# The first product of the last network as three products of high and low halves, its norm's factor and offset in the weights and bias, and the places of all steps redrawn

## The edit

The float32 weights fc1 are multiplied by the norm's factor (row by row) and kept as a high and a low half; the norm's offset times the unscaled weights (four products of one column each) is added to the bias. The transposed rows go out of PSUM as a high half on ScalarE and a low half on VectorE, and each of the four chunks of the product becomes three products. Two small tiles of constants move to shared space. The table of places is new for nearly all steps.

```diff
--- before.py
+++ after.py
@@ -72,22 +72,21 @@
 
 
 STEPS_AT = {
-    "pe": {"attend": (0, 2, 4, 5, 9, 13, 20, 21, 22, 25, 27, 28, 29, 31, 32), "feed": (4, 5, 17), "turn": (2,),
-           "route": (4, 6, 17, 19, 21, 27, 28, 28), "later_consts": (3, 26), "first_route": (7, 11, 23, 23, 26, 26, 26, 26),
-           "first_consts": (16, 16), "last_attend": (0, 0, 0, 0, 3, 3, 4, 19, 24, 24, 28, 29, 29, 30, 30),
-           "last_feed": (24, 29, 32)},
-    "dve": {"attend": (0, 0, 0, 3, 6, 6, 9, 13, 14, 15, 18, 18, 21, 23, 26, 31, 32), "feed": (0, 1, 16), "turn": (0,),
-            "route": (0, 4, 5, 8, 11, 16, 17, 17, 17, 19, 21, 21, 30, 30), "later_consts": (3, 15), "split_later": (7, 12),
-            "first_route": (0, 0, 0, 0, 1, 15, 15, 15, 15, 15, 15, 20, 32, 32), "first_consts": (0, 0),
-            "split_first": (24, 26), "last_attend": (0, 0, 1, 6, 6, 6, 6, 8, 8, 24, 24, 24, 27, 30, 31, 32, 32),
-            "last_feed": (26, 28, 32)},
-    "act": {"attend": (1, 2, 4, 13, 13, 19, 21, 23, 24, 24, 24, 29, 31), "feed": (4, 4), "turn": (1,),
-            "route": (0, 4, 15, 22, 22, 23, 23, 26, 29, 30), "later_consts": (13, 13), "split_later": (4, 12),
-            "first_route": (0, 1, 12, 12, 21, 24, 24, 24, 27, 27), "first_consts": (0, 1), "split_first": (16, 23),
-            "last_attend": (0, 0, 0, 0, 5, 17, 17, 27, 30, 30, 30, 30, 32), "last_feed": (31, 32)},
-    "pool": {"attend": (9, 26, 26), "feed": (23,), "turn": (2, 22), "route": (11, 22), "later_consts": (5, 29),
-             "first_route": (0, 14), "first_consts": (0,), "last_attend": (5, 14, 14), "last_feed": (11,)},
-    "sp": {"feed": (10,), "route": (28,), "first_route": (22,), "last_feed": (26,)},
+    "pe": {"attend": (0, 2, 3, 5, 9, 13, 20, 21, 21, 25, 27, 28, 29, 31, 32), "feed": (4, 6, 18), "turn": (2,),
+           "route": (4, 4, 17, 19, 21, 27, 28, 28), "later_consts": (5, 20, 28), "first_route": (3, 4, 9, 20, 22, 22, 22, 23),
+           "first_consts": (5, 5), "last_attend": (10, 10, 11, 11, 11, 11, 11, 23, 23, 23, 26, 26, 27, 31, 32),
+           "last_feed": (20, 30, 32)},
+    "dve": {"attend": (0, 0, 0, 3, 3, 3, 9, 12, 13, 15, 19, 20, 22, 27, 30, 31, 32), "feed": (1, 2, 16), "turn": (0,),
+            "route": (1, 3, 3, 4, 11, 17, 17, 19, 21, 21, 23, 27, 30, 30), "later_consts": (13, 27), "split_later": (4, 16),
+            "first_route": (0, 0, 0, 0, 1, 5, 6, 6, 6, 6, 7, 7, 22, 22), "first_consts": (0, 3), "split_first": (18, 18),
+            "last_attend": (2, 3, 3, 3, 3, 3, 4, 11, 12, 14, 27, 30, 31, 31, 31, 31, 31), "last_feed": (23, 30, 32)},
+    "act": {"attend": (1, 2, 4, 12, 12, 19, 19, 20, 22, 24, 24, 31, 32), "feed": (3, 4, 4), "turn": (1,),
+            "route": (1, 5, 12, 20, 21, 21, 23, 26, 31, 31), "later_consts": (13, 32), "split_later": (4, 11),
+            "first_route": (0, 1, 15, 15, 15, 17, 17, 23, 23, 23), "first_consts": (0, 5), "split_first": (15, 16),
+            "last_attend": (0, 6, 6, 6, 6, 6, 6, 11, 20, 20, 24, 27, 32), "last_feed": (18, 31, 32)},
+    "pool": {"attend": (0, 10, 18), "feed": (0,), "turn": (4, 5), "route": (3, 5), "later_consts": (3, 21),
+             "first_route": (1, 21), "first_consts": (2,), "last_attend": (0, 14, 14), "last_feed": (7,)},
+    "sp": {"feed": (19,), "route": (28,), "first_route": (23,), "last_feed": (32,)},
 }
 
 
@@ -164,8 +163,9 @@
         PT = exps[:, T * H * S:].rearrange("p (j c q) -> p j c q", j=T, c=HP)
         KM, fc1_q, fc2_q, fc1_s, fc2_s = places("KM", GB * HP * S, ((HID,), mybir.dt.int32), ((HC, D), mybir.dt.int32),
                                                 ((HID,), fp32), ((HC, D), fp32))
+        fc1_raw = fc1_s
         KM = KM[:, :].rearrange("p (b c k) -> p b c k", b=GB, c=HP)
-        Dm, w_rows, slot_rows, slot_sq = places("Dm", T * H * S, ((4, D), fp32), ((4, D), fp32), ((4, D), fp32))
+        Dm, w_rows, slot_rows, slot_sq, m1_in, vec_rows = places("Dm", T * H * S, ((4, D), fp32), ((4, D), fp32), ((4, D), fp32), ((MH, 3), fp32), ((128,), fp32))
         Dm = Dm[:, :].rearrange("p (j h k) -> p j h k", j=T, h=H)
 
 
@@ -176,7 +176,6 @@
         decayT = sb("decayT", 128)
         power = sb("power", 2 * T)
         half_power = sb("half_power", 4)
-        vec_rows = sb("vec_rows", 128)
         vecs = sb("vecs", NVEC)
         g12 = sb("g12", 1)
         slot_n = sb("slot_n", 4)
@@ -189,14 +188,14 @@
         wv_half = sb("wv_half", 2, HP, DK)
         bv_row = sb("bv_row", D)
         bo_all = sb("bo_all", D)
-        m1_in = sb("m1_in", MH, 3)
         m1_row = sb("m1_row", MH)
         m1_half = sb("m1_half", 2, 3, MH)
         m2_rows = ctx.enter_context(nc.sbuf_tensor("m2_rows", [MH, 2, MH], fp32))
         m2_half = sb("m2_half", 2, MH)
         m3_half = sb("m3_half", 2, 64)
         b3_all = sb("b3_all", 1)
-        fc1 = sb("fc1", HID)
+        fc1_hi, fc1_lo = split("fc1", HID)
+        fc1_b = sb("fc1_b", HC)
         fc2 = sb("fc2", HC, D)
         fb2_half = sb("fb2_half", D)
 
@@ -268,7 +267,7 @@
         y3 = sb("y3", T, D)
         h3 = sb("h3", T, D)
         acc = sb("acc", T, D)
-        h3T = sb("h3T", TOK)
+        h3T_hi, h3T_lo = split("h3T", TOK)
         uT = sb("uT", HC, TOK)
         res = sb("res", T, D)
 
@@ -322,7 +321,7 @@
             S_up Dm0_ready Dm1_ready e1_ready e2_ready stats_ready hid1_up hid1_ready hid2_up hid2_ready t_up zt_ready
             inv_t_ready Dt_ready P_ready PT_up PT_dve PT_act av_up ao_ready aoT_up aoT_ready o_up x3_ready
             a_pow_asked a_pow_ready attend_step f_pow_asked f_pow_ready
-            h3_ready y3_ready h3T_up h3T_ready u_up u_ready z_up acc_step acc_ready res_ready out_done""".split()
+            h3_ready y3_ready h3T_up h3T_hi_ready h3T_lo_ready fc1_ready fc1_b_up u_up u_ready z_up acc_step acc_ready res_ready out_done""".split()
         s = {n: ctx.enter_context(nc.semaphore(n)) for n in names}
         block = ctx.enter_context(nc.Block())
         VECS, MATS, CASTS = 11, 7, 7
@@ -550,6 +549,11 @@
                 pe.wait_ge(s["mats_in"], 16 * MATS)
                 transposes(at[0], w_rows, "w_up", 4)
                 pe.transpose(mix[:, 0:MH], m2_rows[:, :, :].rearrange("p a m -> p (a m)"), ident[0:MH, 0:MH]).then_inc(s["w_up"], 1)
+                yield
+                pe.wait_ge(s["fc1_ready"], 1)
+                for c in range(HC):
+                    ins = pe.matmul(mix[:, c:c + 1], fc1_raw[:, 128 * c:128 * c + 128], vecs[:, C_LB:C_LB + 1], start=True, stop=True)
+                ins.then_inc(s["fc1_b_up"], 1)
                 yield
                 pe.wait_ge(s["later_consts"], 1)
                 yield
@@ -790,10 +794,10 @@
                     pe.wait_ge(s["V_ready"], nth(g + 1, T, T))
                 transposes(b0, h3, "h3T_up")
                 yield
-                pe.wait_ge(s["h3T_ready"], nth(g, 1, 1))
+                pe.wait_ge(s["h3T_lo_ready"], nth(g, 1, 1))
                 for c in range(HC):
-                    ins = pe.matmul((b0, b1)[c // 2][:, TOK * (c % 2):TOK * (c % 2) + TOK], fc1[:, 128 * c:128 * c + 128], h3T[:, :],
-                                    start=True, stop=True)
+                    k = slice(128 * c, 128 * c + 128)
+                    ins = product((b0, b1)[c // 2][:, TOK * (c % 2):TOK * (c % 2) + TOK], (fc1_hi[:, k], fc1_lo[:, k]), (h3T_hi[:, :], h3T_lo[:, :]))
                     if c % 2:
                         ins.then_inc(s["u_up"], 1)
                 yield
@@ -933,10 +937,13 @@
                 yield
 
             def feed(g):
+                act.wait_ge(s["h3T_up"], nth(g, 1, 1))
+                act.activation(h3T_hi[:, :], feed_banks(g)[0][:, 0:TOK], ACT.Copy).then_inc(s["h3T_hi_ready"], 1)
+                yield
                 for c in range(HC):
                     act.wait_ge(s["u_up"], nth(g, 2, c // 2 + 1))
                     ins = act.activation(uT[:, c, :], feed_banks(g)[c // 2][:, TOK * (c % 2):TOK * (c % 2) + TOK], ACT.Silu,
-                                         bias=vecs[:, C_FB + c:C_FB + c + 1])
+                                         bias=fc1_b[:, c:c + 1])
                     if c % 2:
                         ins.then_inc(s["u_ready"], 1)
                         yield
@@ -1007,12 +1014,15 @@
                     dve.tensor_copy(m3_half[p, half, :], vecs[p, C_M3:C_M3 + 1].to_broadcast([MH, 64]))
                 pre(dve.tensor_scalar(fb2_half[:, :], fb2_half[:, :], 0.5, None, ALU.mult))
 
-                dve.tensor_scalar(fc1[:, :], fc1_q[:, :], -128.0, None, ALU.add)
-                pre(dve.tensor_scalar(fc2[:, :, :], fc2_q[:, :, :], -128.0, None, ALU.add))
-                dve.tensor_tensor(fc1[:, :], fc1[:, :], fc1_s[:, :], ALU.mult)
-                dve.tensor_tensor(fc2[:, :, :], fc2[:, :, :], fc2_s[:, :, :], ALU.mult).then_inc(s["later_consts"], 1)
+                pre(dve.scalar_tensor_tensor(fc1_raw[:, :], fc1_q[:, :], -128.0, fc1_s[:, :], ALU.add, ALU.mult))
```

(12 more changed lines are left out.)

## The computation

```python
def _L1_ffn_ref(x, ln_gamma, ln_beta, fc1_q, fc1_scales, fc1_bias, fc2_q, fc2_scales, fc2_bias):
    residual = x
    mu = jnp.mean(x, axis=-1, keepdims=True)
    var = jnp.mean(jnp.square(x - mu), axis=-1, keepdims=True)
    h = (x - mu) * jax.lax.rsqrt(var + EPS) * ln_gamma + ln_beta
    hf = h.reshape(-1, H)
    w1 = _dequant(fc1_q, fc1_scales, G)        # (q - 128) * scale, 128 x 512
    y = jax.nn.silu(hf @ w1 + fc1_bias)
    w2 = _dequant(fc2_q, fc2_scales, G)        # 512 x 128
    z = y @ w2 + fc2_bias
    return residual + 0.5 * z.reshape(residual.shape)
```

## The kernel as it stood

| | before |
|---|---|
| median of 3 runs | 462.84 us (462.35 to 463.53) |
| profiled execution, time | 462.18 us |
| its span | 460.2 us |
| TensorE matmul busy | 427.3 us (93%) |
| TensorE weight load busy | 361.9 us (79%) |
| VectorE busy | 350.0 us (76%) |
| ScalarE busy | 311.4 us (68%) |
| GpSimd busy | 56.2 us (12%) |
| share of the chain that ended last on TensorE | 80% |

### Profiler output for the unedited kernel

One profiled execution on the slowest core, in us unless ns is written; L12 is line 12 of the kernel. 1 busy time (PEld: TensorE's weight loads), 2 busy tenths in 40 slices (PEclk: granted clock), 3 DMA queues, 4 the chain that ended last, 5 costly groups with the idle time before them and its releaser, 6 DMA issues.

```text
span 460.2 us, 12158 instructions
## 1 busy us (share of the span) xinstructions
PE 427.3 (93%) x4828; PEld 361.9 (79%) x4828; DVE 350.0 (76%) x878; ACT 311.4 (68%) x589; POOL 56.2 (12%) x100
## 2 busy tenths in 40 slices
PE   6589999999999999999999999999999999897396
PEld 4369888878988797988887898888887898785285
DVE  4848658986988877986898787987898686638662
ACT  3465746894878847893978757883888577742551
POOL 5000003000220023001210022001300040001012
PEclk9869999999999999999999999999999999999699
DMA  3950000000001000100001000100000000000000
GB/s 112 326 163 26 2 1 24 1 2 1 2 1 36 1 1 0 34 0 0 0 0 34 0 0 0 34 0 1 2 2 13 1 3 1 14 1 1 0 1 23
DMA packets 15361, 10.00 MB, mean 22 GB/s; under 512 B 1078, under 2 KB 13920, under 8 KB 15328
## 3 DMA queue, kind: packets, MB, share of 16 engines
q1 hardware_dynamic: 15328, 9.53, 7.0%
HBM read 8.48 MB, written 1.05 MB: 21 GB/s over the span
## 4 chain that ended last, share of the span: by engine, by line
PE 80%; ACT 8%; DVE 6%; SPq 2%; issue 2%; DMA 2%; POOL 0%; ACTq 0%; DVEq 0%; POOLq 0%
PE pair L598 20%; PE hid L527 8%; PE hid L528 6%; PE hid L529 6%; PE mix L746 3%; PE at L706 3%; PE at L740 3%; PE ra L631 3%; PE mix L570 3%; PE at L795 2%; PE at L625 2%; PE mix L807 2%; ACT C L876 2%; PE ra L660 2%; PE hid L651 2%
## 5 line engine op out<-in xcount | busy, mean ns | idle before, releaser
L851 ACT ACTIVATE hT<-hid,vecs 128x256 f32<-128x256 f32 x256 | 103.4, 474 | 67.8 <-PE hid L529 66.9
L598 PEld LDWEIGHTS pair<-w,hT 128*64 128x64 f32 x2048 | 110.7, 137 | 24.7 <-issue 20.0
L598 PE MATMUL pair<-w,hT 128*64 128x128 f32 x2048 | 124.3, 275 | 0.2 <-ACT hT L851 0.2
L527 PE MATMUL hid<-slotsT_hi,w_hi 128*128 128x256 f32 x256 | 82.7, 323 | 3.2 <-DVE slotsT_lo L1131 2.3
L528 PE MATMUL hid<-slotsT_lo,w_hi 128*128 128x256 f32 x256 | 72.7, 284 | 0.0
L529 PE MATMUL hid<-slotsT_hi,w_lo 128*128 128x256 f32 x256 | 72.5, 283 | 0.0
L527 PEld LDWEIGHTS hid<-slotsT_hi,w_hi 128*128 128x128 f32 x256 | 49.1, 192 | 8.7 <-issue 5.4
L528 PEld LDWEIGHTS hid<-slotsT_lo,w_hi 128*128 128x128 f32 x256 | 49.2, 192 | 0.5
L529 PEld LDWEIGHTS hid<-slotsT_hi,w_lo 128*128 128x128 f32 x256 | 49.0, 191 | 0.0
L497 POOL TENSOR_TENSOR f_pow<-f_pow_in,power 128x4 f32<-128x4 f32 x8 | 8.1, 1017 | 257.8 <-DVE f_pow_in L1246 257.8
L1060 DVE TENSOR_TENSOR eo<-pair,b_all 128x512 f32<-128x512 f32 x32 | 21.9, 683 | 14.1 <-PE pair L598 14.1
(11 more groups left out here) (225 smaller groups left out, 820.4 us busy)
## 6 DMA issues: line engine op xcount, KB each, us to landing
exps<-in_L_ffn_w SPq DMA_DIRECT2D x4, 512.0 KB, 6.3
w<-in_L_ffn_w SPq DMA_DIRECT2D x4, 512.0 KB, 7.5
ctx_in<-in_ctx SPq DMA_DIRECT2D x8, 128.0 KB, 2.2
x_in<-in_x SPq DMA_DIRECT2D x8, 128.0 KB, 2.1
out<-res SPq DMA_DIRECT2D x8, 128.0 KB, 1.8
KM<-in_L_ffn_fc_q SPq DMA_DIRECT2D x2, 256.0 KB, 4.6
KM<-in_L_ffn_fc_scales SPq DMA_DIRECT2D x2, 256.0 KB, 5.0
Dm<-in_L_ffn_slot_embeds SPq DMA_DIRECT2D x1, 256.0 KB, 3.3
```

The source lines that it names most:

```text
L527: pe.matmul(out, lhsT[0], rhs[0], start=True, stop=False)
L598: ins = pe.matmul(pair[64 * k:64 * k + 64, 128 * b:128 * b + 128], hT[:, p, k, c, 64 * b:64 * b + 64], w2[:, 2 * p + k, c, :], start=(c == ...
L851: ins = act.activation(hT[:, e // 2, e % 2, c, :], hid[half][:, TOK * (c % 2):TOK * (c % 2) + TOK], ACT.Gelu, bias=vecs[:, C_B1 + HC * e + ...
```

## A guess before measuring

The prediction took TensorE as the bound through the loop. From 462.8 us it took 3.0 for the loop, 0.7 for the tail and 0.3 for the places, and added 0.7 for constants: 459.5 us, range 457.2 to 461.8 us.

## Measured

New time over old: 0.9957, so close to no change.

| | before | after |
|---|---|---|
| median | 463.22 us (461.57 to 464.96, 20 runs) | 461.47 us (458.07 to 462.79, 20 runs) |
| ratio, 95% interval | | 0.9957 (0.9942 to 0.9971) |
| profiled execution | 462.18 us, span 460.2 us | 461.97 us, span 459.9 us |
| TensorE matmul busy | 427.3 us | 427.1 us |
| VectorE, ScalarE busy | 350.0, 311.4 us | 352.2, 310.8 us |

The change makes the kernel faster by 0.4%: 0.0043 x 463.22 = 2.0 us, with an interval of 1.3 to 2.7 us. The spans of the two profiled executions lie only 0.3 us apart, so the question is first what the change is worth inside, and then where the profile lost it.

What follows compares the result with a forecast made beforehand.

Steps and rivals of the forecast that it cites:

- TensorE is the bound in the loop: Loop of groups: TensorE busy 49.47 of 50 us at full clock, so time taken out of a group comes off the end.
- strongest way to the other side: TensorE stalls in the first group or waits 0.6 us per group for ScalarE's copy: 464.5 us; slower had chance 0.07.
- The size of the product's gain: Last network's first product: eight float32 instructions at about 1.9 us become twelve at 1.4 us, saving about 0.5 us per group.
- The sixth network stage of the loop: Last of the six loop groups credited with the product's saving: about 0.5 us, within 3.0 us over the six.
- The redrawn places in the loop: New table of places inside the loop: can gain little where TensorE is 99% busy.
- The constants: First group: one more VectorE pass at 0.68 us, four small products needing it, TensorE in order behind them; cost 0.7 us.
- The tail: Last two groups: the product saves 0.5 us, then 0.2 us, together 0.7 us; redrawn places perhaps 0.3 us more.
- the very last network: Last group: conversion in series, a 0.38 us copy and a subtraction of at most 0.54 us, leaves 0.2 of 0.6 us saved.
- h3, the normed rows, now stands in the wait for the small network: Tail: the redrawn places put h3 into VectorE's wait for the small network, worth perhaps 0.3 us.

## Looking back

### Why the prediction was right in direction and range, and its gain two thirds too high

The forecast was 459.5 us against 462.8, a gain of 3.3 us, in a range up to 461.8 us. The time is 461.47 us; the gain is 2.0 us (1.3 to 2.7 us).

**The main cause.** The kernel is faster since TensorE bounds the loop and the product takes less of it: with the float32 product put back at the new places a group of the loop took 50.75 us, with the three products of halves 50.45 us, and before the change 50.88 us. So 0.30 of the 0.43 us per group are the product and 0.13 us the redrawn places. Over the loop that brings after from 0.85 us behind to 1.30 us ahead. These sizes repeat: in four profiled executions with the new product at the new places a group took 50.45 to 50.46 us. The median says the same of the product: with the float32 product at the new places the time was 1.0002 of before (0.9977 to 1.0028), against 0.9957 (0.9942 to 0.9971) after. The clock doesn't explain it either: at the same mean granted clock of 0.974 the median of 11 executions of after is 461.19 us, and of 7 of before, beside the experiments, 463.19 us.

**That TensorE is the bound in the loop, and that time taken out of a group comes off the end of it: right,** with the condition that the halves are there in time. At the old places with the same product a group took 51.01 us, longer than before, because ScalarE took the high half behind two other activations and TensorE waited 0.49 us. With that one copy moved a piece earlier a group took 50.59 us. The median didn't gain by it (1.0004 of before, 0.9982 to 1.0026); the profiled execution lost its lead in the tail, at low clock. The prediction had named this wait, 0.6 us in every group, as its strongest way to the other side. The redrawn table keeps it away.

**The size of the product's gain: the step that failed most.** The prediction took 1.9 us for the eight float32 instructions, the printed duration of the group, and 1.4 us for twelve products of halves, which it had from start to start. A printed duration holds the end of the last matmul, which overlaps the next one. By starts on both sides it is 1.73 against 1.40 us, 0.33 us and not 0.5. Over six groups that makes 2.0 us where 3.0 were forecast. The Trainium skill, in "FP8 and Floating Point Precision", section "TensorE Precision Notes", has a true float32 product take 4 passes through the array, of which a product of high and low halves written out leaves the one of low by low away; by this, the trace agrees in its direction, with 1.73 us for four chunks in float32 (0.43 us each) and 1.40 us in halves (0.35 us each). The ratio is 1.24 and not 4 to 3: a quarter of the 0.43 us is 0.108 us, and a product of halves holds TensorE 0.117 us.

**The sixth network stage of the loop.** The prediction gave it 0.5 us as well. The lead at the end of the seventh group was 1.30 us and at the end of the expert stage of the eighth and last 1.32 us, so that group kept almost nothing. Not because the product gained nothing there: with the new places the eighth group took 46.16 us with the float32 product and 45.86 us with the halves, 0.30 us less as in every other group. But before the change it took 45.89 us, so the new places cost it 0.27 us. They add a wait of 0.5 us of TensorE for the small network and leave 0.7 us of the 0.9 us that it waited for the second exponential.

**The redrawn places in the loop, put at next to nothing as TensorE is 99% busy: too low in five groups, and a loss in the eighth.** They took 0.13 us off each of five groups, of which 0.06 us are a shorter wait of TensorE (2.4 us in place of 2.7 us over the five), and gave 0.27 us back in the eighth: 0.4 us net.

**The constants, 0.7 us: right in size.** After was 0.82 us behind when the first group ended; without the four products for the bias the first group, from the addition eo for its first pair of experts to that for its fourth, was 0.89 us shorter (24.71 against 25.60 us). TensorE was held 0.79 us by them, in order and fully exposed. That VectorE's longer row of operations delays TensorE as well is not seen: with the old product and its shorter row, at the same places, the same stretch took 24.68 us. The 0.82 us by itself would be weak evidence, as the same mark moved by up to 2.6 us between executions of kernels that are alike up to there.

**The tail, forecast at 0.7 us for the product and 0.3 us for the places: half of it.** From the first maximum of the last group's scores to x3, the sum behind its attention, it took 24.20 us instead of 24.68 us, 0.48 us less, of which 0.33 us again are the product. The two executions can be compared here, as the clock was back at 1.00 in both 1.6 to 1.7 us behind the start of the last scaling of the scores. In the very last network nothing was left: the copy on ScalarE (0.38 us) and the subtraction on VectorE (0.42 us) in series took 0.31 us more than the single operation of 0.54 us, with the handing over, and the product gave 0.3 us back. That h3, the normed rows, now stands in the wait for the small network is so, but its transposes, moved ahead of the small network's second product, held that up by about 0.1 us, and 0.15 us of the 0.3 us are left for the places.

**What the prediction didn't have: the clock of the tail.** In the profiled execution the granted clock fell to 0.50 (1.2 GHz) from 418.1 to 421.5 us and the way from x2 (the sum behind the second layer, for the last group) to the first maximum of the scores took 8.18 us instead of 6.72 us. With three idle products (whose result nobody reads) in the idle time of TensorE the clock stayed at 1.00 there and the stretch took 6.72 us. Of the executions of after, 5 of 20 had a mean clock of 0.970, at 461.94 to 462.46 us; of before, beside the experiments, 1 of 26, and with the idle products put in none of 21. The mean holds the low stretch ahead of the first group too, so this is a hint and not a count of dips. The median with three of them was 0.9955 of before, and that of after 0.9957, so no gain of the median by them is shown.

Put together from the two traces: + 0.82 for the first group, - 2.14 to x2 of the last group, - 0.48 from the first maximum to the last x3, + 0.01 from there to the last result make - 1.79 us, beside the 1.75 us between the medians and the 2.0 us of the ratio. With the 1.46 us of the dip it is - 0.33 us, the difference of the two profiled spans. That this sum comes so near the medians is partly luck: its first term is read from one execution of each kernel, and that mark moves by up to 2.6 us with the clock ahead of the first group. What doesn't hang on it are the differences inside the loop.

### What to carry to other kernels

Price matmuls by the distance of their starts, with the first instruction of another kind behind them as the far end, and on both sides of a comparison. An operand split over two engines brings a chain of its own: look where the copy falls in the order of the engine that makes it, as one entry there decided here between 51.01 and 50.59 us per group. Read a gain of a few tenths of a per cent from the distance of marks inside the loop, where groups repeat to 0.03 us, and neither from two profiled spans, which here differed by less than one stretch of low clock costs, nor from the place of one mark counted from the start. When a table of places is drawn anew, look at the last iteration by itself: here the places that gained 0.13 us in a full group lost 0.27 us in the one without a successor.

### What the runs showed of the hardware that was not expected

The granted clock fell behind idle time of TensorE as short as 1.7 us with sparse work around it, in five of the six profiled executions that had no idle products put in there; before had the same idle time and kept 1.00. What decides between the two is open.

The clock falls a second time in the tail, while TensorE waits 7.1 us for VectorE (before and after alike). In the eight profiled executions that fall came 2.0 to 5.1 us behind the start of VectorE's second subtraction of the maximum. In seven of them the clock stayed low for 10.2 us, and in the one without the bias products for 13.7 us. So its end did not keep its distance to the work: the last scaling of the scores (Dm) began at 436.88 us after and the clock was up again at 438.5 us, while without the bias products it began at 435.16 us and the clock was up only at 440.1 us. From the scaling to the last x3 it then took 11.52 us instead of 9.88 us. 1.6 us were so given back in a stretch in which the two kernels are alike.

A third low stretch lies ahead of the first group and sets where everything behind it stands. In after it lasted from 18.8 to 32.3 us and the first group ended at 66.35 us; with three idle products in the tail, so with the same instructions up to there, it lasted from 18.3 to 25.1 us and the first group ended at 63.78 us. These 2.6 us are more than the whole gain of the change. The Trainium skill, in "TensorE: Matmul & The Clock Gate", section "What's actually happening", has two levels of this clock, and a rise that falls elsewhere from run to run; by this, the traces agree, with 0.50 and 1.00 as the only levels that held, and the rise at 32.3 and 25.1 us in these two executions.
